# Delta layer: v's second projection split in two and placed inside the triangular inverse

## What was changed

`project` takes a list of chunks of the contraction. For the fourth projection (ct = 3, the second value head) the first chunk's products go between level 0's X and Y steps, the second chunk's between level 0 and level 1. The first chunk waits for the copy of the second projection out of its PSUM region, as before; the second chunk signals that the projection is complete. The number of products is unchanged.

```diff
-            def project(t, ct):
+            def project(t, ct, chunks=range(KT)):
 
-                if ct >= 2:
+                if ct >= 2 and 0 in chunks:
                     pe.wait_ge(raw_done, t * 4 + ct - 1)
-                for c in range(KT):
+                for c in chunks:
                     for h in range(2):
                         done = pe.matmul(ps[:, 2 * (ct % 2) + h, :], w_in[:, c, ct * P:(ct + 1) * P],
                                          k.xT[:, c, h * 512:(h + 1) * 512], start=c == 0, stop=c == KT - 1)
-                done.then_inc(proj_ready, 1)
+                if KT - 1 in chunks:
+                    done.then_inc(proj_ready, 1)
...
-            def level(t, n):
+            def level(t, n, next_too=False):
...
                     done.then_inc(x_ready, 1)
+                if next_too:
+                    project(t + 1, 3, (0,))
                 if n == 0:
                     pe.wait_ge(u_loaded, t * (24 * BLK) + 24 * BLK)
...
                     pe.wait_ge(w_loaded, t * 16 + 32)
-                    for ct in range(4):
+                    for ct in range(3):
                         if ct < 2:
                             pe.wait_ge(v_ready, t * 4 + 2 * ct + 2)
                         project(t + 1, ct)
-                level(t, 0)
+                level(t, 0, next_too=more)
+                if more:
+                    project(t + 1, 3, (1,))
                 level(t, 1)
```

## The program it belongs to

```python
mixed = silu(causal_depthwise_conv1d(x @ W_qkv, conv_w))   # q, k, v of each head
attn = -(k_beta @ k.T * decay_mask), strictly lower
attn = (I - attn)^-1                                      # by forward substitution
value_corrected = attn @ v_beta
```

## The kernel as it stood

| | |
|---|---|
| median of 3 runs | 1970.52 us (1970.38 to 1976.68) |
| the profiled execution's own time | 1975.4 us |
| its span in the trace | 1973.6 us |
| mean granted TensorE clock | 0.956 of full speed |
| TensorE busy | 1834.4 us (93%) |
| VectorE busy | 1281.2 us (65%) |
| ScalarE busy | 1002.5 us (51%) |
| GpSimd busy | 147.6 us (7%) |

### One profiled run, no edit

One profiled execution on the slowest core, in us unless ns is written; L12 is line 12 of the kernel. 1 busy time (PEld: TensorE's weight loads), 2 busy tenths in 40 slices (PEclk: granted clock), 3 DMA queues, 4 the chain that ended last, 5 costly groups with the idle time before them and its releaser, 6 DMA issues. The chain is left out here.

```text
span 1973.6 us, 29532 instructions
## 1 busy us (share of the span) xinstructions
PE 1834.4 (93%) x9972; PEld 1329.4 (67%) x9972; DVE 1281.2 (65%) x3325; ACT 1002.5 (51%) x2341; POOL 147.6 (7%) x125
## 2 busy tenths in 40 slices
PE   6899999999999999999999874899999999999897
PEld 3678768777776876877787662455555566776654
DVE  5788888788877878888888758422223544454535
ACT  5667776676666767667767441211111344444411
POOL 1011011101101101110110100100000000000000
PEclk8899999999999999999999886899999999999999
DMA  2101110110111011011011100032232000000010
GB/s 88 33 12 28 40 28 16 35 38 14 27 39 29 15 36 40 7 33 40 15 27 26 22 33 0 26 92 80 89 93 78 27 27 27 13 14 12 20 40 29
DMA packets 134867, 68.45 MB, mean 35 GB/s; under 512 B 108720, under 2 KB 117424, under 8 KB 134448
## 3 DMA queue, kind: packets, MB, share of 16 engines
q1 hardware_dynamic: 134704, 66.45, 13.2%
HBM read 59.01 MB, written 7.41 MB: 34 GB/s over the span
## 5 line engine op out<-in xcount | busy, mean ns | idle before, releaser
L440 PE MATMUL ps<-xT,w_in 128*128 128x512 f32 x512 | 227.3, 602 | 15.1 <-DMA w_in<-in_w_in 7.1
L440 PEld LDWEIGHTS ps<-xT,w_in 128*128 128x128 f32 x512 | 97.7, 193 | 135.1 <-issue 126.9
L1383 PE MATMUL ps<-xT,m_w 128*128 128x512 f32 x400 | 181.4, 596 | 1.1 <-PEq L108 1.1
L922 DVE SCALAR_TENSOR_TENSOR conv<-raw,conv_cur,conv 128x1020 f32<-128x1020 f32 (+2 forms) x96 | 121.8, 1283 | 46.4 <-ACT conv L699 44.1
L1420 ACT ACTIVATE m_sg<-ps 128x512 f32<-128x512 f32 x50 | 29.9, 597 | 220.7 <-PE ps L1383 220.7
L1463 DVE TENSOR_TENSOR m_mid<-ps,m_weight 128x512 f32<-128x512 f32 x44 | 30.4, 692 | 165.4 <-PE ps L1383 165.4
L922 DVE SCALAR_TENSOR_TENSOR vT<-raw,conv_cur,vT 128x1020 f32<-128x1020 f32 (+2 forms) x96 | 135.2, 1409 | 2.3
L1383 PEld LDWEIGHTS ps<-xT,m_w 128*128 128x128 f32 x400 | 76.5, 192 | 76.4 <-issue 73.9
L466 PE MATMUL ps<-w_z,xT 128*128 128x256 f32 x512 | 126.5, 380 | 0.0
L594 PE MATMUL ps<-w_out,E 128*128 128x256 f32 x512 | 115.9, 380 | 0.0
L466 PEld LDWEIGHTS ps<-w_z,xT 128*128 128x128 f32 x512 | 96.4, 191 | 19.6 <-issue 7.7
(11 more groups left out here) (291 smaller groups left out, 4007.6 us busy)
## 6 DMA issues: line engine op xcount, KB each, us to landing
m_w<-in_m_w SPq DMA_DIRECT2D x25, 384.0 KB, 3.3
w_in<-in_w_in SPq DMA_DIRECT2D x16, 512.0 KB, 4.6
m_weight<-m_comb_rows SPq DMA_DIRECT2D x20, 256.0 KB, 4.2
x_w<-in_x_w SPq DMA_DIRECT2D x8, 640.0 KB, 3.8
w_z<-in_w_in SPq DMA_DIRECT2D x16, 256.0 KB, 3.2
w_out<-in_w_out SPq DMA_DIRECT2D x16, 256.0 KB, 2.9
d_blocks_out<-blk_uu SPq DMA_DIRECT2D x16, 256.0 KB, 2.9
f_raw<-in_f_w SPq DMA_DIRECT2D x8, 384.0 KB, 3.0
```

Of the source, the lines that this page charges most:

```text
L440: done = pe.matmul(ps[:, 2 * (ct % 2) + h, :], w_in[:, c, ct * P:(ct + 1) * P], k.xT[:, c, h * 512:(h + 1) * 512], start=c == 0, stop=c == ...
L922: ins = dve.scalar_tensor_tensor(to, src, conv_cur[:, w:w + 1], to, ALU.mult, ALU.add)
L1383: done = pe.matmul(ps[:, 4 + 2 * half + m, :], w_gu[q][:, m, c, :], k.xT[:, c, half * HALF:(half + 1) * HALF], start=c == 0, stop=c == KT - 1)
```

## On the chip

The kernel now needs 1.5% more time.

The changed kernel takes 2000.9 us (median of 4 runs, 1999.82 to 2010.56) against 1971.95 us of the kernel before (median of 4 runs): 1.0151 times, 95% interval 1.0119 to 1.0183. It is slower, by some 29 us. The profiled execution of the changed kernel is the slowest of its four, so the traces lie a little further apart: spans of 2008.8 and 1973.6 us, 35.2 us more.

A forecast was written before the change was run, and what follows sets the result against it. The prediction took TensorE to bound the delta layer nearly everywhere, with no work removed and only waits to fill. About +0.25 us a turn over 15 turns gave some 4 us more, 1974 us, range 1963 to 1984 us.

The forecast's parts named there:

- the sum: Over 15 turns: about +0.25 us each, from +0.2 us in the first turn shown and +0.3 us in the next.
- The way to the other side: ScalarE's later copy hides behind the norms' matmuls, saving 1.05 us stalls in some ten turns: near 1960 us; faster 0.2.

## Review

### Why the prediction was wrong

The prediction was 1974 us, 0.2% slower, with a range of 1963 to 1984 us and a change within 0.3% held likeliest (0.45); the kernel takes 2000.9 us. The loss is some 29 us instead of 3.5. Below, the halves are the four matmuls of each chunk of the moved projection, level 0's second step is its Y step, a plus is the time behind the start of the turn's projections, and a late turn is one of every second in which VectorE ends the convolution's taps so late that the second step waits for its copy. What is told by turns is read from one profiled execution of each kernel.

**The main cause.** The second half of the projection stands behind level 0's second step, where it holds up level 1 and mostly runs at half the clock: in 12 of 15 turns it took 3.0 to 3.8 us instead of 1.98. With that half moved alone, and the first left ahead of level 0, the kernel took 2002.84 us against 1970.12 before, 1.0174 times; with the second half alone between the two steps of level 0 it took 1968.56 us, 0.9984 times, and with both halves there 1968.13 us, 0.9995 times. All of the loss lies ahead of level 1: its start moved from +20.26 to +23.45 us on the mean, and from there to the solve it took 10.52 us, against 11.18 before. Two things make the place dear, and the traces part them by the turns in which the clock didn't fall.

- *The order.* Where VectorE is late with the taps, the second step can't start sooner than it did, so all of the second half lies on the path: with the second step at +16.04 to +16.09 us and the clock at 1.00, the solve started at +32.02 us with the half behind the step (in a run that added four throwaway matmuls ahead of the first half) and at +30.30 with both halves ahead of it: 1.7 us. Where VectorE isn't late, the change costs 0.1 us at full clock (+30.34 against +30.20 us).
- *The clock.* The granted clock falls to 0.50 in most turns, before as after, during level 0 and level 1. Before, it was low over the end of level 0 and the small matmuls of level 1, whose first step also waits for VectorE's transposes (at full clock it took 2.60 us, and 2.08 where the second half gave them time): a stretch of 3.5 to 4 us put the solve off by 0.3 to 0.6 us, one of some 7 us, in four turns, by 2.0 to 2.5 us. The change puts four matmuls of 512 columns there, which took up to 3.78 us instead of 1.98. It also makes the wait ahead of the second step, 1.24 to 1.72 us in the late turns, behind which the clock fell in every one of them; it had fallen in every one before, too, and what grew is the time at the low clock, from 4.71 to 6.86 us a turn over all turns.

An estimate of the shares, from the means of the profiled executions, which lie 35 us apart: take a turn at full clock, with its second step at +14.41 and its solve at +30.34 us after, +15.94 and +30.20 before, and put the second step to its mean start. That gives 30.34 + (15.49 - 14.41) = 31.42 us for the solve after and 30.50 before, so the order costs 0.9 us a turn or 13 us; the remaining 1.6 us a turn, 22 us, go with the clock. Of the same size are the 19.5 us by which the second halves, in all, took longer than 1.98 us each.

**The prediction's steps, one by one.**

- That in a turn in which VectorE isn't late (the one that starts at 487.58 us in the trace before) the second step starts near 502.0 instead of 503.52, and that such a turn loses 0.2 us: right at full clock, where the step started at +14.41 us instead of +15.94 and the loss was 0.1 us. In the turn of the same place after the change (from 502.54 us) the clock fell, and it lost 1.8 us (solve at +32.03 against +30.20).
- That ScalarE's copy of the projection comes 1 us later there, so that what level 1 gains is waited for again ahead of level 2: it came 2.8 us later (+21.84 against +19.05 us), since it waited for a second half at half clock. What it then costs is small: TensorE's waits for VectorE's transposes ahead of level 2 went from 3 to 11 and from 0.6 to 2.3 us in all, and from level 1 to the solve that turn took 10.30 us against 10.55, so the gain was not lost again. In the late turn from 555.40 us, where 2.58 us of ScalarE's idle time were to take up most of the delay, the copy came 6.1 us later (+25.34 against +19.28), and from level 1 to the solve it still took 10.30 us against 11.5.
- That the second step can't start earlier in a late turn (the one from 555.40 us) and TensorE idles before it: right in the main. On the mean of the late turns it started 0.1 us earlier, behind waits of 1.24 to 1.72 us; in the turn of the same place it started 0.8 us earlier, behind 1.24 us.
- That the second half adds 1.75 us in that turn and 4.83 - 3.78 = 1.05 us of stall in the second step is given back, so that the turn loses only 0.3 us: this step failed. The 1.05 us were no stall that products could fill; the granted clock was 0.59 and 0.50 there. The moved products didn't fill it but met it: the second step went to 5.97 us and the second half took 3.78. The late turns lost 3.55 us each; even at full clock the second half cost 1.7 us there.
- No term of the sum priced a matmul by the clock of the place it moves to: each half stood at 1.75 us. That is the term that was left out.
- The way to the other side, 1960 us by such stalls saved in ten turns, fell with the same step; it also lay outside the stated range.

The Trainium skill, in "TensorE: Matmul & The Clock Gate", section "HAM oscillation — how this bites in real kernels", tells of a kernel in which waits for DMA between groups of matmuls throttle TensorE again, so that the next group starts cold at half rate. The trace agrees with that in the late turns as far as it goes: 0.50 followed waits of 1.24 to 1.72 us, shorter ones than in the Trainium skill's example, and with these waits filled by throwaway products the low clock of those turns went from 8.4 to 3.2 us. With the fill, the clock also fell in each of the six other turns, with no wait ahead of the step; there the measurement decides.

**What stays open.** What brings the clock down in turns without a wait isn't settled: it fell in 12 of 14 turns before the change, in 11 of them with at most 0.2 us of wait ahead of level 0's second step. What ran just ahead of these 11 falls, at +18.9 to +20.9 us, were the 64-column matmuls of that step, with no gap above 0.2 us; that they bring the clock down is not shown. And the split between order and clock is an estimate; VectorE's copy of the convolution weights made earlier, meant to take the lateness away alone, moved the step by 0.8 of the 1.5 us, and that kernel took 1994.81 us, 1.0117 times the kernel before (1.0067 to 1.0168), not clearly apart from the change's 1.0151.

### What to carry to other kernels

Before dense products are moved into a gap, read the granted clock of the place they go to, beside its idle time: a group that takes longer in one turn than in another may run at a lower clock, and then it isn't room to be filled. Ask of each piece whether what it stands in front of is already late: between two steps, where TensorE would wait, the moved half was free, and one step further on it cost 1.7 us in each late turn at full clock and met half the clock besides. What a low clock costs depends on what runs under it: here 3.5 to 4 us of it over small matmuls that also wait for another engine cost 0.3 to 0.6 us, and four 512-column matmuls under it cost up to 1.8 us.

### What the runs showed of the hardware that was not expected

- The granted clock fell to 0.50 while the records show TensorE without a gap: with the throwaway products in front, in the turn at 505.57 us, 512-column matmuls ran from +12.5 to +16.2 us, level 0's second step followed at once, and the clock stood at 0.85 in the two microseconds from +17.4 us and at 0.50 in the four behind them, over the second half (windows with TensorE's busy time first and the granted clock third from the end):

```profile
523.00:525.00 2.00, 2.00 (x18) 2.00 (x17) 1.49 (x5) 1.69 (x2) 0.31 (x2) 0.85 0.00 0
525.00:527.00 2.00, 2.00 (x8) 1.66 (x8) 1.25 (x5) 0.00 (x0) 2.00 (x1) 0.50 0.00 0
527.00:529.00 2.00, 2.00 (x4) 0.67 (x2) 0.92 (x4) 0.00 (x0) 0.13 (x1) 0.50 0.00 0
```

- Adding 1.75 us of useless matmuls to a turn put its solve 2.1 us earlier where they filled a wait of TensorE (means of the late turns, +33.10 instead of +35.22 us), and 2.35 us later where they didn't (+34.15 instead of +31.80). The whole kernel took 2009.53 us with them, against 2000.9 with the change alone.
